# Dense down products placed before the sorted tiles, weight loads reordered, routing tables moved to the convolution stage

### Which function is being tuned?

```python
h = _L0_tok_ref(x, ...)                       # patch convolution, window attention, class attention
h = concatenate([broadcast(cls_tok), h], axis=1)
h = h + _L0_attn_ref(_layernorm(h), ...)      # 16 heads, causal, linear position bias
h = h + _L0_ffn_ref(_layernorm(h), gate_w, gate_up_w, down_w)

def _L0_ffn_ref(x, gate_w, gate_up_w, down_w):   # 8 experts, 512 hidden units, 2 picked per token
    probs = softmax(x @ gate_w)
    top_probs, top_idx = top_k(probs, 2)
    top_probs = top_probs / sum(top_probs)
    gate_up = einsum('nd,edh->enh', x, gate_up_w)
    hidden = silu(gate_up[..., :F]) * gate_up[..., F:]
    expert_out = einsum('enf,efd->end', hidden, down_w)
    ...                                          # the two picked experts, weighted and summed
```

### What was edited?

TensorE runs all eight gate-up parts first, then the three down products of expert 0 and two of the three of expert 1; the turn of the first sorted rows stands ahead of the second of these. One product of expert 1 stays at the end. SyncE issues the gate-up weights of the second sorted tile after the scatter has landed and two tiles of rows are asked for. The split of expert 1's down weights and the adds (`accumulate`) move accordingly on ScalarE, VectorE and GpSimd. The routing's tables, all but `repeat`, are made on VectorE in the convolution stage.

```diff
@@ -77,7 +77,7 @@
 RING = 3
 ROW_RING = 4
 SUM_BANK = {2: 4, 0: 7, 1: 2}
-LATE_BANK = {2: 3, 0: 0, 1: 1}
+LATE_BANK = {1: 1}
 
 
 QKV = {"qkv_cls": (7, (0,)), "qkv0": (0, (1, 2)), "qkv1": (1, (3, 4)), "qkv_pool": (4, (5,))}
@@ -519,12 +519,14 @@
             expert = [sp.value_load(tile_expert[0:1, s:s + 1], min_val=DENSE, max_val=E - 1) for s in range(RING)]
             tile_a(0, expert[0])
             tile_b(0, expert[0])
-            tile_a(1, expert[1])
             expert += [sp.value_load(tile_expert[0:1, s:s + 1], min_val=DENSE, max_val=E - 1) for s in range(RING, SLOT_TILES)]
             sp.wait_ge(scattered, PICKS * RT * 16)
-            for s in range(ROW_RING):
-                tile_rows(sp, s)
+            tile_rows(sp, 0)
+            tile_rows(sp, 1)
+            tile_a(1, expert[1])
             tile_b(1, expert[1])
+            tile_rows(sp, 2)
+            tile_rows(sp, 3)
             tile_a(2, expert[2])
             tile_a(3, expert[3])
             tile_b(2, expert[2])
@@ -1027,7 +1029,7 @@
                 pe.wait_ge(tile_out_split, s + 1)
                 pe.wait_ge(back_done, s + 1)
                 if s == 0:
-                    pe.wait_ge(acc_done, 2 * RT)
+                    pe.wait_ge(acc_done, 2 * RT + 2)
                 for j, _ in OUT_BANKS:
                     for px in (HI, LO):
                         mm = pe.matmul(bank[SUM_BANK[j]][:, 0:C], back[:, s % 2, j * P:(j + 1) * P], eo[:, s % 2, px, :],
@@ -1045,7 +1047,7 @@
 
             def late_down(j):
 
-                pe.wait_ge(*{2: (rows_split, SLOT_TILES), 0: (tile_silu, SLOT_TILES), 1: (tile_hidden, SLOT_TILES)}[j])
+                pe.wait_ge(tile_hidden, SLOT_TILES)
                 down(1, j, LATE_BANK[j])
 
             for b in (0, 1, 5, 6):
@@ -1053,16 +1055,18 @@
             pe.wait_ge(hid_zero, 1)
             gate_up(0, 0)
             count_picks()
-            for n in range(1, FQ + 2):
+            for n in range(1, DENSE * FQ):
                 gate_up(n % FQ, n)
             for _, b in OUT_BANKS:
                 pe.wait_ge(drained[b], len(FILLS[b]))
             for i, (j, b) in enumerate(OUT_BANKS):
                 pe.wait_ge(acc_done, i + 1)
                 down(0, j, b)
-            gate_up(2, FQ + 2)
-            gate_up(3, FQ + 3)
-            rows_turn(0)
+            for i, (j, b) in enumerate(OUT_BANKS[0:2]):
+                pe.wait_ge(acc_done, RT + i + 1)
+                if i:
+                    rows_turn(0)
+                down(1, j, b)
             for s in range(SLOT_TILES):
                 tile_gate_up(s)
                 if s + 1 < SLOT_TILES:
@@ -1071,11 +1075,8 @@
                     tile_out(s - 1)
                 if s > 1:
                     give_back(s - 2)
-                if s + 1 == SLOT_TILES:
-                    late_down(2)
                 hidden_turn(s)
             give_back(SLOT_TILES - 2)
-            late_down(0)
             tile_out(SLOT_TILES - 1)
             add_repeated()
             late_down(1)
@@ -1416,15 +1417,17 @@
             for n in (FQ, FQ + 1):
                 silu(n)
                 hidden_hi(n)
+                down_hi(1, 2 * (n - FQ))
+                down_hi(1, 2 * (n - FQ) + 1)
             tile_weights_hi(0, 0)
+            silu(FQ + 2)
             tile_weights_hi(0, 1)
-            silu(FQ + 2)
-            tile_weights_hi(0, 2)
             hidden_hi(FQ + 2)
             silu(FQ + 3)
+            tile_weights_hi(0, 2)
+            hidden_hi(FQ + 3)
+            tile_weights_hi(0, 3)
             rows_hi_copy(0)
-            tile_weights_hi(0, 3)
-            hidden_hi(FQ + 3)
             for s in range(SLOT_TILES):
                 if s:
                     hidden_copy(s - 1)
@@ -1438,9 +1441,6 @@
                     rows_hi_copy(s + 1)
                     tile_weights_hi(s + 1, 2)
                     tile_weights_hi(s + 1, 3)
-                if s == 0:
-                    for q in range(FQ):
-                        down_hi(1, q)
                 if s:
                     out_hi(s - 1)
             hidden_copy(SLOT_TILES - 1)
@@ -1618,10 +1618,9 @@
             for j in range(RT):
                 for i in range(PICKS):
                     scatter(i, j)
-            way_back(0)
             for q in range(FQ):
                 down_lo(1, q)
-            for s in range(1, SLOT_TILES):
+            for s in range(SLOT_TILES):
                 way_back(s)
 
 
@@ -1730,11 +1729,14 @@
 
             dve.memset(mhalf[:, :], -0.5).then_inc(init_done, 1)
 
-            def tables():
-
-                dve.wait_ge(tables_done, TABLES - 2)
+            def repeat_table():
+
                 dve.tensor_copy(repeat[:, B:P], ident[:, B:P]).then_inc(repeat_done, 1)
                 dve.tensor_copy(repeat[:, 0:B], ident[:, B - 1:B].broadcast_to([P, B])).then_inc(repeat_done, 1)
+
+            def tables():
+
+                dve.wait_ge(tables_done, TABLES - 2)
                 dve.tensor_scalar(ahead_of[:, :], token_row[:, 0:P], pid[:, 0:1], None, ALU.is_gt).then_inc(tables_done, 1)
                 dve.tensor_scalar(counted[:, 2, :], pid[:, :].broadcast_to([P, SPARSE]), B - 1.5, None, ALU.is_ge).then_inc(tables_done, 1)
                 earlier, later = const("earlier"), const("later")
@@ -1817,6 +1819,8 @@
             patches_lo(4)
             turned_lo(2)
             window_mean(0)
+            dve.wait_ge(con_in, 32)
+            tables()
 
             group_moments(4)
             patches_lo(5)
@@ -1918,7 +1922,7 @@
             wait_full(dve, 1, "agg1")
             dve.tensor_scalar(aggT[:, 1, :], bank[1][:, 0:P], bv[:, 1:2], None, ALU.add).then_inc(drained[1], 1)
             local_moments(1)
-            tables()
+            repeat_table()
 
 
             wait_full(dve, 3, "gs")
@@ -2113,17 +2117,20 @@
             hidden(FQ + 1)
             hidden_lo(FQ)
             hidden_lo(FQ + 1)
-            for i, (j, b) in enumerate(OUT_BANKS):
-                accumulate(0, j, b)
             tile_weights_lo(0, 0)
+            hidden(FQ + 2)
             tile_weights_lo(0, 1)
-            hidden(FQ + 2)
-            tile_weights_lo(0, 2)
             hidden_lo(FQ + 2)
             hidden(FQ + 3)
+            hidden_lo(FQ + 3)
+            accumulate(0, 2, 4)
+            tile_weights_lo(0, 2)
+            accumulate(0, 0, 7)
+            tile_weights_lo(0, 3)
+            accumulate(0, 1, 2)
+            accumulate(1, 2, 4)
             rows_lo(0)
-            tile_weights_lo(0, 3)
-            hidden_lo(FQ + 3)
+            accumulate(1, 0, 7)
             for s in range(SLOT_TILES):
                 if s + 1 < SLOT_TILES:
                     tile_weights_lo(s + 1, 0)
@@ -2134,8 +2141,6 @@
                         tile_weights_lo(s + 1, piece)
                 if s:
                     out_lo(s - 1)
-            accumulate(1, 2, LATE_BANK[2])
-            accumulate(1, 0, LATE_BANK[0])
             out_lo(SLOT_TILES - 1)
             accumulate(1, 1, LATE_BANK[1])
             for i, (j, _) in list(enumerate(OUT_BANKS))[1:]:
```

More of the change, by code:

```diff
@@ L1731, in _ @@
             dve.memset(mhalf[:, :], -0.5).then_inc(init_done, 1)
+            def repeat_table():
+                dve.tensor_copy(repeat[:, B:P], ident[:, B:P]).then_inc(repeat_done, 1)
+                dve.tensor_copy(repeat[:, 0:B], ident[:, B - 1:B].broadcast_to([P, B])).then_inc(repeat_done, 1)
             def tables():
                 dve.wait_ge(tables_done, TABLES - 2)
-                dve.tensor_copy(repeat[:, B:P], ident[:, B:P]).then_inc(repeat_done, 1)
-                dve.tensor_copy(repeat[:, 0:B], ident[:, B - 1:B].broadcast_to([P, B])).then_inc(repeat_done, 1)
                 dve.tensor_scalar(ahead_of[:, :], token_row[:, 0:P], pid[:, 0:1], None, ALU.is_gt).then_inc(tables_done, 1)
```

### What does the profiler show before the change?

How to read it: one execution, slowest core, us unless ns; L and a number is a source line. 1 busy time by engine, 2 the same in 40 slices (tenths; PEclk the granted TensorE clock), 3 DMA queues, 4 the chain that set the end, 5 groups by cost and what they waited for, 6 DMA issues and landing times.

```text
span 224.3 us, 3585 instructions
## 1 busy us (share of the span) xinstructions
PE 202.4 (90%) x1192; PEld 177.1 (79%) x1192; DVE 145.9 (65%) x339; ACT 114.8 (51%) x248; POOL 79.3 (35%) x105
## 2 busy tenths in 40 slices
PE   1899999999999989969879999937899999999992
PEld 1898989897988768748668898935688888888892
DVE  1565955647999978664974289643696666666222
ACT  3664294735245545325324374524697777777110
POOL 3037093655451412652276506402272222221200
PEclk9999999999999999997999999995899999999999
DMA  6999992000950000000000003948549997841002
GB/s 218 336 378 365 320 328 77 3 0 3 344 218 0 0 3 0 0 1 3 0 0 0 3 1 107 358 171 306 232 127 415 369 315 287 322 122 64 0 3 70
DMA packets 10063, 32.92 MB, mean 147 GB/s; under 512 B 1191, under 2 KB 5629, under 8 KB 8381
## 3 DMA queue, kind: packets, MB, share of 16 engines
q1 hardware_dynamic: 7848, 29.40, 36.9%
q10 hardware_dynamic: 1908, 2.50, 3.5%
q0 software_dynamic: 288, 0.79, 0.9%
HBM read 30.18 MB, written 2.51 MB: 146 GB/s over the span
## 4 chain that ended last, share of the span: by engine, by line
PE 60%; DVE 19%; DMA 7%; issue 4%; POOL 3%; ACT 3%; SPq 2%; ACTq 0%; DVEq 0%
PE bank L1003 14%; PE bank L554 10%; PE bank L1021 8%; PE bank L631 6%; DMA expert_rows<-pe_rows,dest_row 3%; PE bank L1033 3%; DMA raw<-xb 3%; POOL expert_rows L1558 2%; PE bank L855 2%; PE bank L1012 2%; PE bank L966 2%; PE bank L578 2%; DVE split L1753 2%; PE bank L864 1%; DVE stats L1634 1%
## 5 line engine op out<-in xcount | busy, mean ns | idle before, releaser
L1003 PE MATMUL bank<-split 128*128 128x512 f32 x120 | 32.8, 425 | 0.9 <-DVE split L2088 0.9
L1565 POOL TENSOR_SCALAR split<-token_row,window 128x384 fp32r<-128x384 f32 x10 | 13.4, 1341 | 44.8 <-PE bank L1033 36.5
L1003 PEld LDWEIGHTS bank<-split 128*128 128x128 f32 x120 | 23.3, 202 | 6.5 <-DVE split L2088 1.3
L554 PE MATMUL bank<-split 128*128 128x256 f32 (+1 forms) x225 | 28.3, 284 | 0.2
L554 PEld LDWEIGHTS bank<-split 128*128 128x128 f32 (+1 forms) x225 | 27.5, 191 | 0.8 <-DVE split L1755 0.6
L631 PE MATMUL bank<-split 128*128 128x512 f32 x108 | 26.5, 397 | 0.0
L1484 POOL TENSOR_TENSOR rstd<-veps,mhalf 128x1 f32<-128x1 f32 (+2 forms) x17 | 14.3, 844 | 27.4 <-DVE veps L1641 27.3
L631 PEld LDWEIGHTS bank<-split 128*128 128x128 f32 x108 | 19.8, 188 | 3.9
L2081 DVE TENSOR_TENSOR split<-raw,split 128x512 fp32r<-128x512 f32 x24 | 16.6, 730 | 6.6 <-ACT split L1380 6.6
L1156 ACT ACTIVATE kv_rows<-bank,rstd 128x512 f32<-128x512 f32 x18 | 12.0, 688 | 10.1 <-PE bank L631 9.3
L1504 POOL TENSOR_TENSOR window<-window,pe_rows 128x256 f32<-128x256 f32 x14 | 12.9, 921 | 8.6 <-ACT pe_rows L1094 8.1
(11 more groups left out here) (259 smaller groups left out, 424.9 us busy)
## 6 DMA issues: line engine op xcount, KB each, us to landing
raw<-ffn_w SPq DMA_DIRECT2D x6, 1024.0 KB, 5.6
kv_rows<-ffn_w SPq DMA_DIRECT2D x4, 1024.0 KB
raw<-xa SPq DMA_DIRECT2D x5, 768.0 KB
raw<-ffn_w SPq DMA_DIRECT2D x2, 1536.0 KB, 8.2
raw<-ffn_w SPq DMA_DIRECT2D x6, 512.0 KB, 5.1
kv_rows<-ffn_w SPq DMA_DIRECT2D x4, 512.0 KB, 6.3
tok<-tok_w SPq DMA_DIRECT2D x1, 1536.0 KB, 12.9
expert_rows<-zero_row SPq DMA_DIRECT2D x1, 1290.0 KB, 13.4
```

Source lines behind the costliest of these rows:

```text
L554: mm = pe.matmul(bank[b][:, 0:C], xs[0:n, g % 2, px, a:a + P], cws[0:n, pw, k, :], start=(k == 0 and m == 0), stop=(k == len(KCH) - 1 and ...
L1003: mm = pe.matmul(bank[half][:, :], xst[:, s % 2, px, c * P:(c + 1) * P], aws[:, piece, pw, :], start=(c == 0 and m == 0), stop=(c == CC - ...
L1565: pool.tensor_scalar(back[:, s % 2, :], token_row[:, :], xr[:, s % ROW_RING, ROW_TOKEN:ROW_TOKEN + 1], None, ALU.is_equal).then_inc(back_d ...
```

### What were the times without the change?

| what | value |
|---|---|
| runs | 224.77, 225.28, 229.29 us; median 225.28 us |
| the profiled execution | 226.11 us, of which the profile's span is 224.3 us |
| mean granted TensorE clock | 0.976 |
| granted clock from 152 to 158 us / from 102 to 104 us | 0.50 / 0.50 |
| busy share of the span | TensorE 90%, VectorE 65%, ScalarE 51%, GpSimd 35% |
| longest wait of TensorE after 134 us | 3.9 us, before the first turn of sorted rows (L988), for the read of `expert_rows` |
| wait of TensorE before L761 (class values) | 2.13 us, for VectorE's L1946 |
| mean moved by DMA from 140 to 150 us | 292 GB/s, DMA engines busy 0.79 |

### What was expected?

TensorE was taken to bind from 160 us, and before that its 3.9 us wait for sorted rows with half clock behind. Gains 2.9 + 4.4 + 2.5 = 9.8 us, less 1 us for small waits: 216.5 us, range 212.8 to 220.0.

### What happened to the run time?

New time over old: 0.9719, so faster.

The changed kernel took 218.51 us (median of four runs, 217.18 to 219.23), the kernel before 225.03 us (median of four runs, one more than the table above has): the ratio is 0.9719, with a 95% interval of 0.9642 to 0.9796. One run of the kernel before (229.29 us) was a slow one, and the ratio leaves it out. The change is faster by 2.8%, inside the range of the prediction and 2.0 us above its time.

A forecast was written before the change was run, and what follows sets the result against it.

The forecast's parts named there:

- The end: TensorE's late part, where it never rests from 160 us: two down products of 1.44 us leave, 2.9 us off.
- The tables: Class scores wait for VectorE's tables until 95.47 us; moving them saves about 2 us, with TensorE's rest and clock 2.5.
- the clock at 102 to 104 us: Low TensorE clock after the class values; with the rest before L761 gone, perhaps this goes too: 0.5 us more.
- The rows: Sorted rows' scatter, no longer sharing DMA engines with the second tile's 1 MB, lands at about 150 us, not 151.8.
- the second tile's start: Sorted stage: wait filled, first gate-up near 152 at full clock, second tile at about 156 instead of 160.4: 4.4 us off.
- 1 us off the sum: Allowance for new small waits, taken off the 9.8 us gain.

### Why was the prediction right in its direction and too hopeful by 2 us?

The main cause of the gain is the dense work in TensorE's wait for the sorted rows. With the tables moved in both, the kernel with the down products in their old place took 223.64 us and the one with them in the wait 218.84 us, both with the weights in the old order and on the same chip: 4.8 us. In the traces of the kernels before and after, it comes from two places. Two down products left the end, where TensorE never rests (2.70 us less from the second sorted gate-up to the end). And TensorE rested 1.44 us in that wait instead of 3.93 and 0.92 us, and its clock was 1.00 behind it instead of 0.50, so that the first sorted gate-up took 3.02 us instead of 5.50. The 4.8 us are somewhat more than the dense work's own: the profiled execution with the down products in their old place also waited 1.0 us for a later read of rows, which the other did not.

- **The end** was put at 2.9 us, for two products of 1.44. Measured: 2.70. Right.
- **The tables** were put at 2.5 us. With the tables alone the kernel gained 2.7 us; with them alone put back it took 221.14 us. In the trace, from the first turn of convolved rows to the first scatter, they brought 3.4 us; the profiled execution had lost 1.46 us ahead of that, where both kernels are the same. The mechanism was as forecast: the class scores no longer wait for VectorE, and the clock at 102 to 104 us is 1.00 instead of 0.50. They cost nothing in the convolution stage, and took 1.4 us there, not the 3.2 that their old place showed.
- **The rows** were put at 1.8 us earlier, since the scatter would not share the DMA engines with the second tile's weights. Measured: the scatter landed 12.56 us after its issue instead of 14.47. Right, but worth nothing that the runs can tell in this kernel: with the weights back in the old order the time was 218.84 us, against 218.51, and the ratios to the kernel before were 0.9705 and 0.9719. Without the dense work in the wait, holding the weights was worth some 1.4% (ratios 0.9888 and 0.9753). The two parts fill the same wait, so their gains do not add.
- **The step that failed** is the 4.4 us for the second tile's start: that TensorE would go through expert 1's first down product without a rest (to 150 us) and begin the first sorted gate-up near 152, some 1.4 us earlier behind the scatter than before. Measured: 2.28 us from the first scatter to the second gate-up (25.00 to 22.72), all of it from the clock's upper level in the first gate-up. The first gate-up began 18.21 us after the first scatter, before the change 18.00: no earlier at all. The forecast followed TensorE, the rows and the transfers, and left out what VectorE does in that stretch. There the split of the first sorted tile's weights stands ahead of expert 1's last hidden parts and of the adds that free the banks, and it took 2.29 us instead of 0.69, because GpSimd's four subtractions (2.82 us, moved there by the change itself) ran beside it. TensorE rested 1.44 us for it. The rest is of the kind for which the forecast had taken 1 us off the sum.

The cause of TensorE's rest was tested twice. With expert 1's last hidden parts put ahead of the first sorted tile's weights on VectorE and ScalarE, the rest fell to 0.55 us, but the next VectorE operation with two inputs in SBUF took 1.94 us instead of 0.49. With GpSimd writing zeros in place of subtracting, so that it read nothing, the split took 0.69 us, the rest was gone, and the first gate-up began 16.33 us after the first scatter; the forecast's own times make it 16.6 (152 less the 135.37 of the kernel before). In three traces the held-up operation ended 0.35 to 0.56 us after GpSimd's last subtraction (145.00 after 144.44; 144.56 after 144.01; 143.49 after 143.14), so that nearly all of it ran behind them. The Trainium skill, page "SBUF — State Buffer", section "Who interferes with whom", says that a VectorE instruction with two SBUF inputs contends with a GpSimd instruction that reads SBUF, and not with one that only writes it. The traces agree: 2.29 and 2.86 us beside the subtractions, 0.69 us beside the writes of zeros.

The parts were put at 9.8 us together, 8.8 with that 1 us off. The traces show 2.70 + 3.38 + 2.28 = 8.36 us, and the start, where both kernels have the same instructions, took 1.46 us back, which leaves 6.9. So, by luck, the sum came as near as it did because the tables brought 0.9 us more than forecast; and in the profiled execution 1.46 us of what was missing is its start.

What stays open: the start differs by up to 2.1 us between the profiled executions (the first turn of convolved rows begins at 21.53 to 23.60 us) with the same instructions; it was not studied.

### What carries over to other kernels?

Work moved into an engine's wait pays there only as far as its own inputs are ready, so follow those inputs through every engine that makes them, in that engine's order, before counting the wait as filled. Two remedies for one wait need not add, and here they did not: ask of each what is left of the wait once the other is in. When a change moves a GpSimd operation that reads SBUF, look at which VectorE operations with two SBUF inputs it will now run beside, and price those at up to their row plus the GpSimd time still to run.

### What did the runs show of the hardware that was not expected?

- In the changed kernel VectorE did not come in between GpSimd's back-to-back subtractions: it waited out what was left of all four (with the weights in the old order an operation of 0.69 us begun at 141.70 beside subtractions that ended at 144.01 took 2.86 us). In the kernel before, where the same four stood later, the two engines took turns: VectorE's splits came in between, and GpSimd's four took 3.85 us instead of 2.82. What decides between the two is open.

```profile
159.91 2.44 DVE L2081 TENSOR_TENSOR split<-raw,split 128x512 fp32r<-128x512 f32 x3
160.95 3.85 POOL L1548 TENSOR_TENSOR split<-raw,split 128x256 fp32r<-128x256 f32 x4 [7.80 <-ACT split L1223]
```

- Small operations were held up too, one with a single tile as its input among them: two 128x64 steps took 1.28 and 1.22 us beside three GpSimd subtractions of 1.24 us each, about one of them apiece, and 0.20 and 0.22 us without.
- A rest of 1.44 us (expert 1's first down product) left the clock at 1.00, one of 2.1 us (class values) or of 2.23 and 0.92 us (sorted rows) was followed by 0.50. But in the first convolutions of the changed kernel one of 1.29 us was followed by 0.57 from 16 to 20 us, so the length of the last rest alone does not say what the clock will do.
- Reads of 129 KB of sorted rows took 7.5 to 8.3 us from issue to use in three of the kernels (the changed kernel with expert 1's hidden parts first; the kernel before with the new tables, with and without the held weights), at a time when the DMA engines were 0.75 to 0.96 busy, mostly with weights, and TensorE waited 0.8 to 1.1 us for them in all. In the idle stretch ahead of the first tile such a read took 2 us.
